# Two weights sent earlier, and the first stage ordered by a list per engine

**Profiler page.** One profiled execution on the slowest core, in us unless ns is written; L12 is line 12 of the kernel. 1 busy time (PEld: TensorE's weight loads), 2 busy tenths in 40 slices (PEclk: granted clock), 3 DMA queues, 4 the chain that ended last, 5 costly groups with the idle time before them and its releaser, 6 DMA issues.

```text
span 304.8 us, 7187 instructions; the slowest of 8 cores (300.6 to 304.8 us)
## 1 busy us (share of the span) xinstructions
PE 280.7 (92%) x1906; PEld 262.4 (86%) x1906; DVE 229.4 (75%) x617; ACT 123.7 (41%) x282; POOL 167.3 (55%) x316
## 2 busy tenths in 40 slices
PE   8499888889897999999999999999999998999992
PEld 7498658789897999999999999999989876789771
DVE  1587578987977688797796797697978787877565
ACT  3355865655032224414404205214142477564441
POOL 3154858787787686756746846437202034551073
PEclk9979999999998899999999999999999999999998
DMA  6999941000000000000000000000000000011001
GB/s 153 305 273 125 310 151 77 3 0 2 2 3 0 1 2 0 4 0 2 1 2 1 4 0 0 3 0 2 2 2 0 1 3 0 2 35 37 1 11 60
DMA packets 5702, 12.06 MB, mean 40 GB/s; under 512 B 800, under 2 KB 2976, under 8 KB 5536
## 3 DMA queue, kind: packets, MB, share of 16 engines
q1 hardware_dynamic: 5664, 11.61, 14.1%
HBM read 10.56 MB, written 1.05 MB: 38 GB/s over the span
## 4 chain that ended last, share of the span: by engine, by line
PE 63%; DVE 9%; issue 8%; POOL 7%; DMA 5%; SPq 3%; ACT 2%; DVEq 1%; POOLq 0%; ACTq 0%
PE b_X L106 26%; PE b_F L106 14%; PE c_S L106 7%; DMA x<-x_in 5%; PE c_Y L106 3%; PE c_T L1855 3%; DVE x L1822 2%; POOL b_rstd L1001 2%; DVE b_acc L1364 1%; SPq L283 1%; PE b_X L1478 1%; PE a_kvp L584 1%; PE b_X L1480 1%; PE b_X L1479 1%; PE c_T L106 1%
## 5 line engine op out<-in xcount | busy, mean ns | idle before, releaser
L106 PE MATMUL b_X<-w_lo,b_h2T_hi 128*128 128x384 f32 x224 | 71.7, 320 | 2.8 <-DVE b_acc L1364 2.6
L106 PE MATMUL b_X<-w_hi,b_h2T_hi 128*128 128x384 f32 x224 | 69.7, 311 | 0.0
L106 PE MATMUL b_X<-w_hi,b_h2T_lo 128*128 128x384 f32 x224 | 69.4, 310 | 0.0
L1364 DVE SCALAR_TENSOR_TENSOR b_acc<-b_X,b_mask,b_acc 128x384 f32<-128x384 f32 x112 | 59.7, 546 | 9.3 <-ACT b_acc L1169 5.1
L106 PEld LDWEIGHTS b_X<-w_lo,b_h2T_hi 128*128 128x128 f32 x224 | 42.6, 190 | 4.6 <-issue 4.2
L106 PEld LDWEIGHTS b_X<-w_hi,b_h2T_hi 128*128 128x128 f32 x224 | 42.6, 190 | 0.2
L106 PEld LDWEIGHTS b_X<-w_hi,b_h2T_lo 128*128 128x128 f32 x224 | 42.6, 190 | 0.0
L1731 POOL TENSOR_TENSOR x<-x,c_term 128x256 f32<-128x256 f32 x24 | 17.7, 737 | 23.9 <-ACT c_term L1771 21.5
L1141 ACT ACTIVATE b_u<-x,b_negmur,b_rstd 128x256 f32<-128x256 f32 x14 | 7.7, 594 | 33.3 <-POOL b_negmur L1032 33.3
L999 POOL TENSOR_SCALAR b_ve<-b_mv 128x2 f32<-128x2 f32 x24 | 6.3, 262 | 26.6 <-DVE b_mv L1248 25.2
L1001 POOL TENSOR_TENSOR b_rstd<-b_ve,minus_half 128x2 f32<-128x2 f32 x24 | 18.2, 757 | 3.6
(11 more groups left out here) (296 smaller groups left out, 864.0 us busy)
## 6 DMA issues: line engine op xcount, KB each, us to landing
x<-x_in SPq DMA_DIRECT2D x3, 512.0 KB, 9.5
raw_early<-Wkvq SPq DMA_DIRECT2D x4, 384.0 KB, 20.6
w_raw<-Wkvq SPq DMA_DIRECT2D x4, 384.0 KB, 12.7
w_raw<-xT_in SPq DMA_DIRECT2D x2, 512.0 KB, 11.2
wo_raw<-Wo SPq DMA_DIRECT2D x1, 1024.0 KB, 4.9
out<-x SPq DMA_DIRECT2D x4, 256.0 KB, 2.5
a_xT<-xT_in SPq DMA_DIRECT2D x2, 256.0 KB, 4.4
x<-x_in SPq DMA_DIRECT2D x2, 256.0 KB, 6.7
```

The source lines that it names most:

```text
L106: last = eng.matmul(out, a, b, start=(begin and i == 0), stop=(end and i == n - 1))
L1364: dve.scalar_tensor_tensor(out=acc[:, b % 2, i, 0:w], in0=expert_bank(k)[:, 0:w], scalar=mask[:, b % 2, i, e:e + 1], in1=acc[:, b % 2, i, ...
```

**Timings so far.**

- time, median of 3 runs: 305.62 us (305.29 to 305.68)
- profiled execution, its own time: 306.37 us
- its span on the slowest core (core 4): 304.8 us
- spans of the 8 cores: 300.6 to 304.8 us
- busy share: TensorE, VectorE, GpSimd, ScalarE: 92%, 75%, 55%, 41%
- chain that ended last, by engine: TensorE 63%, VectorE 9%, GpSimd 7%, DMA 5%
- moved by transfers, whole span: 12.06 MB

**Computes.**

```python
# setup: x [4, 2048, 256]; HEADS = 8; E = 8 experts; D = 128
def attn(x):                                   # x is the layer norm of the input
    q = (x @ Wq).reshape(B, L, 8, 32)
    feat = elu(q) + 1                          # queries and keys
    KV = einsum('nshd,nshv->nhdv', feat, q / L)
    Z = 1 / (einsum('nlhd,nhd->nlh', feat, feat.sum(axis=1)) + 1e-6)
    msg = (einsum('nlhd,nhdv,nlh->nlhv', feat, KV, Z) * L).reshape(B, L, 256) @ Wm
    x = x + layernorm(msg, g1, b1)
    return x + layernorm(relu(msg @ W1) @ W2, g2, b2)
def ffn(x):                                    # x is the layer norm of the stream
    logits = l2norm(x) @ l2norm(sim, axis=0) - sigmoid(gates)
    m = logits > 0, or the top 2 where no logit is
    r = softmax(where(m, relu(logits), -1e9))
    q, k, v = (einsum('tc,ecd,te->td', x, W, m) for W in (q_proj, k_proj, v_proj))
    o = causal_softmax(q k^T / sqrt(128)) v    # one sequence per batch
    return einsum('td,edc,te->tc', o, o_proj, m * r)
x = x + attn(norm(x)); x = x + ffn(norm(x))    # norm without gain or bias
```

**Patch.** SyncE sends Wm and W1 directly behind the rows of block 0 instead of ahead of the rows of block 3; sim and the gates follow the rows of block 3; g1, g2, b1 and b2 come as one vector of 1024 numbers in one transfer instead of four. The first stage is cut into named steps and every engine has a list for it; project_q, values_keys, split_high and the statistics become steps of half a block each. A step `name:b:k` is half k of block b. fold_weights:0 turns Wm, fold_weights:1 and :2 are the two products with W1. Each step keeps its waits, and gets those that the old order had made needless. The lists of the second and third stage (PE_START to POOL_END, PE_ATTEND to POOL_ATTEND) have the same steps in a new order, which is left out here.

```diff
+PE_FIRST = """project_q:0:0 project_q:0:1 project_q:1:0 project_q:1:1 fold_weights:0 values_keys:0:0 values_keys:0:1
+    project_q:2:0 project_q:2:1 project_q:3:0 sim_norms project_q:3:1 values_keys:1:0 values_keys:1:1 fold_weights:1
+    values_keys:2:0 values_keys:2:1 turn_features values_keys:3:0 values_keys:3:1 fold_weights:2 turn_kv den
+    fold_gw:0 fold_gw:1 turn_scaled key_sums fold_g"""
+DVE_FIRST = """split_near:0:0 stats_of:0:0 centre_wq wq_low stats_of:0:1 moments:0 split_near:0:1 split_near:1:0 split_near:1:1
+    stats_of:1:0 stats_of:1:1 negatives:0:0 negatives:0:1 moments:1 features:0:0 features:0:1 stats_of:2:0
+    split_near:2:1 stats_of:2:1 stats_of:3:0 negatives:1:0 split_near:3:1 moments:2 sim_square negatives:1:1
+    stats_of:3:1 features:1:0 features:1:1 moments:3 sim_sum negatives:2:0 negatives:2:1 features:2:0 features:2:1
+    negatives:3:0 negatives:3:1 features:3:0 features:3:1 sim_split key_column masked_kv key_heads w2_low kvT_copy
+    den scaled_features gw_low:0 gw_low:1 f_low g_low"""
+ACT_FIRST = """split_high:0:0 wq_high split_high:0:1 split_high:1:0 split_high:1:1 scaled_queries:0:0 scaled_queries:0:1
+    exps:0:0 exps:0:1 split_high:2:0 base:0 split_high:2:1 split_high:3:0 split_high:3:1 scaled_queries:1:0
+    fold_copy:0 exps:1:0 scaled_queries:1:1 base:1 exps:1:1 scaled_queries:2:0 scaled_queries:2:1 exps:2:0 exps:2:1
+    scaled_queries:3:0 scaled_queries:3:1 gate_exp exps:3:0 exps:3:1 w2_high fold_copy:1 high_weights:0
+    features_turned fold_copy:2 gw_high:0 gw_high:1 f_high key_sums g_high"""
+POOL_FIRST = """triangle row_scales:0 order_tables base_scales:0 row_scales:1 split_low:2 base_scales:1 split_low:3 row_scales:2
+    row_scales:3 sim_norm sigmoid key_diagonal:0 key_diagonal:1 bias_sum base_scales:2 base_scales:3"""
...
+        def run(text, steps):
+            for name, _, parts in plan(text):
+                steps[name](*parts)
...
                     sp.dma_start(xT(b)[:, :, part], t["xT_in"][:, b, :, part]).then_inc(xT_in[b][k], 16)
-                if b == NB - 1:
-                    sp.dma_start(wm[:, :, :], t["Wm"]).then_inc(wm_in, 16)
-                    sp.dma_start(w1[:, :, :], t["W1"]).then_inc(w1_in, 16)
                 for k in range(n):
                     part = slice(b * TILES + k * TILES // n, b * TILES + (k + 1) * TILES // n)
                     sp.dma_start(x[:, part, :], t["x_in"][:, part, :]).then_inc(x_in[b][k], 16)
                 if b == 0:
-                    sp.dma_start(sim[:, :, :], t["sim"]).then_inc(sim_in, 16)
-                    sp.dma_start(gates[:, 0, :], t["gates"].partition_broadcast(P)).then_inc(sim_in, 16)
+                    sp.dma_start(wm[:, :, :], t["Wm"]).then_inc(wm_in, 16)
+                    sp.dma_start(w1[:, :, :], t["W1"]).then_inc(w1_in, 16)
+            sp.dma_start(sim[:, :, :], t["sim"]).then_inc(sim_in, 16)
+            sp.dma_start(gates[:, 0, :], t["gates"].partition_broadcast(P)).then_inc(sim_in, 16)
             sp.dma_start(w2_raw[:, :, :], t["W2"]).then_inc(w2_in, 16)
-            for dst, name in ((t["g1b"], "g1"), (t["g2b"], "g2"), (b1b, "b1"), (b2b, "b2")):
-                sp.dma_start(dst[:, :], t[name].partition_broadcast(P)).then_inc(vec_in, 16)
+            sp.dma_start(t["vectors"][:, :], t["norms"].partition_broadcast(P)).then_inc(vec_in, 16)
...
+            def stats_of(b, k):
+                p = b % 2
+                dve.wait_ge(x_in[b][min(k, len(x_in[b]) - 1)], 16)
+                dve.wait_ge(mv_ready.sem, mv_ready.at(b - 2))
+                for i in (2 * k, 2 * k + 1):
+                    dve.bn_stats(stats[:, p, i, :], x[:, b * TILES + i, :]).then_inc(st_ready.sem, 1)
             def moments(b):
                 p = b % 2
-                for i in range(TILES):
-                    if i % 2 == 0:
-                        dve.wait_ge(x_in[b][min(i // 2, len(x_in[b]) - 1)], 16)
-                    dve.bn_stats(stats[:, p, i, :], x[:, b * TILES + i, :]).then_inc(st_ready.sem, 1)
                 dve.wait_ge(scale_steps.sem, scale_steps.at(b - 2))
...
-            for b in range(NB):
-                for bank in range(2):
-                    negatives(b, bank)
-                for bank in range(2):
-                    features(b, bank)
-                if b + 2 < NB:
-                    split_near(b + 2, 1)
-                    moments(b + 2)
-                if b == 0:
-                    dve.wait_ge(gate_pe, 1)
-                    dve.tensor_copy(simn[:, 0, :], misc[0][:, 0:E]).then_inc(gate_dve, 1)
...
+            def sim_square():
+                dve.wait_ge(sim_in, 32)
+                dve.tensor_tensor(simsq[:, :, :], sim[:, :, :], sim[:, :, :], ALU.mult).then_inc(sim_squared, 1)
+            def sim_sum():
+                dve.wait_ge(gate_pe, 1)
+                dve.tensor_copy(simn[:, 0, :], misc[0][:, 0:E]).then_inc(gate_dve, 1)
...
-            project_q(0)
-            sim_norms()
-            project_q(1)
-            values_keys(0)
-            project_q(2)
-            fold_weights(0)
-            values_keys(1)
-            project_q(3)
-            values_keys(2)
-            fold_weights(1)
-            turn_features()
-            values_keys(3)
-            fold_weights(2)
...
-    "g1": [C], "b1": [C], "g2": [C], "b2": [C], "Wkvq": [P, 2 * E * W3], "Wo": [P, E * C],
+    "norms": [4 * C], "Wkvq": [P, 2 * E * W3], "Wo": [P, E * C],
```

More of the change, by code:

```diff
@@ L322, in gpsimd, with triangle, order_tables @@
             pool.wait_ge(consts, 16)
[L324 to L337, removed]
+            def triangle():
+                corner = t["bias"][:, 0:P]
+                pool.memset(corner, 0.0).then_inc(bias_steps, 1)
+                pool.memset(t["csum"][:, :, :], 0.0).then_inc(bias_steps, 1)
+                pool.wait_ge(bias_steps, 2)
+                pool.affine_select(out=corner, in_=corner, compare_op=ALU.is_ge, fill=MASKED, base=0,
+                                   pattern=[[-1, P]], channel_multiplier=1).then_inc(bias_steps, 1)
+            def order_tables():
+                after = t["after"]
+                pool.memset(after[:, :, :], 1.0).then_inc(tables, 1)
+                pool.wait_ge(tables, 1)
+                pool.affine_select(out=after[:, :, :], in_=after[:, :, :], compare_op=ALU.is_gt, fill=0.0, base=0,
+                                   pattern=[[-1, E], [1, E]], channel_multiplier=0).then_inc(tables, 1)
+                for e in range(E):
+                    pool.memset(t["beaten"][:, :, e, E:E + 1], float(e)).then_inc(tables, 1)
             def row_scales(b):
@@ L379, in gpsimd, with sim_norm @@
[L379 to L384, removed]
-        def vector(dve):
+            def sim_norm():
+                pool.wait_ge(gate_dve, 1)
+                pool.tensor_tensor(simn[:, 1, :], simn[:, 0, :], t["half"][:, 0:E], ALU.pow).then_inc(gate_pool, 1)
+                pool.wait_ge(gate_pool, 1)
+                pool.tensor_scalar(simn[:, 0, :], simn[:, 1, :], NORM_EPS, None, ALU.max).then_inc(gate_pool, 1)
+                pool.wait_ge(gate_pool, 2)
+                pool.tensor_tensor(simn[:, 2, :], simn[:, 0, :], t["minus_one"][:, 0:E], ALU.pow).then_inc(gate_pool, 1)
@@ new lines, in key_diagonal, with sigmoid @@
+            def key_diagonal(half):
+                pool.wait_ge(ks_steps, 1)
+                pool.tensor_scalar(ksdiag[:, half, :], ident[:, :], kscol[:, half:half + 1], None, ALU.mult).then_inc(ks_diag, 1)
+            def sigmoid():
+                pool.wait_ge(gate_act, 1)
+                pool.tensor_scalar(gates[:, 0, :], gates[:, 1, :], 1.0, None, ALU.add).then_inc(gate_pool, 1)
+                pool.wait_ge(gate_pool, 4)
+                pool.tensor_tensor(t["sig"][:, :], gates[:, 0, :], t["minus_one"][:, 0:E], ALU.pow).then_inc(gate_pool, 1)
@@ L449, in vector @@
[L449 to L455, removed]
@@ L463, in vector, with centre_wq @@
[L463 to L467, removed]
-                              ALU.mult).then_inc(fz_ready, 1)
-            for half in range(2):
+            def centre_wq():
+                dve.wait_ge(wq_sum, 1)
+                dve.scalar_tensor_tensor(out=wq_raw[:, :, :], in0=misc[0][:, 0:C].unsqueeze(1).to_broadcast([P, 2, C]), scalar=-1.0 / C,
+                                         in1=wq_raw[:, :, :], op0=ALU.mult, op1=ALU.add).then_inc(wq_split, 1)
@@ new lines, in w2_low, with key_column, masked_kv @@
+            def w2_low():
+                dve.wait_ge(w2_split, 1)
+                dve.tensor_tensor(t["w2_lo"][:, :, :], w2_raw[:, :, :], t["w2_hi"][:, :, :].bitcast(F32), ALU.subtract).then_inc(w2_split, 1)
+            def key_column():
+                dve.wait_ge(kv_read.sem, kv_read.at(NB - 1))
+                dve.tensor_copy(kscol[:, :].unsqueeze(2), kvp[:, :, P:V1]).then_inc(ks_steps, 1)
+            def masked_kv():
+                dve.wait_ge(kv_read.sem, kv_read.at(NB - 1))
+                dve.wait_ge(consts, 16)
```

(223 more changed lines are left out.)

210 lines of the change are left out of this document (75 added, 135 removed).

**Estimate beforehand.** The prediction took the first stage as bound by transfers until the last rows land, then by a chain of short steps. Its sum: 305.6 - 1.4 + 0.5 - 0.2 = 304.5 us, range 301.8 to 307.2 in 8 of 10 cases.

**Effect.** The kernel now needs 0.62% less time.

The changed kernel takes 303.89 us (median of 4 runs, 303.75 to 304.31), the kernel before 305.65 us beside it. The ratio is 0.9938, with a 95% interval of 0.9909 to 0.9967: 1.9 us (1.0 to 2.8) faster.

A forecast was written before the change was run, and what follows sets the result against it.

The forecast's parts named there:

- the later lists: Second and third stage: the lists there are only reordered, which was given 0.2 us of gain.
- work that moves behind the rows of block 3: First stage: block 1's VectorE and TensorE work moves behind block 3's landing, partly filling TensorE's wait; charged 0.5 us.
- The 1.4 us for the product of W1: First stage: W1 product ahead of block 2 fills TensorE's 1.41 us wait for block 2's features; 1.4 us off.
- Transfers set the pace up to the landing of the last rows: First stage: transfers bound it until x block 3 lands at 27.93 us; VectorE loses only 0.90 us before 28.
- The strongest way to a slower kernel: First stage: ScalarE and VectorE held at block 3 while block 1 is ready, W1 product gaining nothing; about 307.2 us.

**Why the prediction was right, and in which steps it was wrong.**

The total was right: 304.5 us forecast, 303.89 measured, faster as forecast. That was luck: the sum behind it was wrong in both parts, and the errors cancelled. The prediction had the first stage 0.9 us shorter and the rest 0.2; the runs have the first stage 1.8 us longer and the rest 3.1 shorter, as means of the cores.

- **Main cause of the outcome.** The kernel is faster because of the new order of the second and third stage, whose lists the diff above leaves out. With these lists alone in the kernel before, the time was 302.0 us by its ratio of 0.9881 (0.9800 to 0.9963), and the mean span of the cores fell from 301.96 to 298.85 us. From the first matmul of the second stage to the end 255.0 us passed instead of 258.1. The prediction gave the later lists 0.2 us, as they were only reordered; they gave 3.1. It had not looked for a wait that they could remove. One was in the page before: TensorE's expert products idled 2.8 us, 2.6 of them until VectorE's sums b_acc; with the new lists alone 0.8 is left. New waits came in exchange, and TensorE's idle time in that stretch fell by 1.4 us in all, so which steps made the rest of the gain stays open. Where it was made is shown: the new lists of the first block alone took the stretch to 256.65 us, half of the gain, and most of the other half comes where the last block of the second stage passes into the attention.
- **The first stage became slower, not faster.** I had put it at 0.9 us of gain: 1.4 off for filling a wait of TensorE with the product of W1, 0.5 on for work that moves behind the rows of block 3. With the first stage and the transfers changed alone, the mean span rose by 1.8 us (303.10 to 304.51 against 301.24 to 303.11) and the time came to 306.5 us (ratio 1.0030, 0.9998 to 1.0063).
- **The 1.4 us for the product of W1 was not earned.** In the kernel before the wait lay at 30.5 to 31.9 us on the slowest core. In the changed kernel TensorE has half the projection of block 3 and the products of block 1 still to do at that time; on its slowest core TensorE runs without a gap from 26.16 to 41.8 us, and the product is in that row at 34.37 us, with no wait to fill.
- **"Transfers set the pace up to the landing of the last rows" failed.** I had read it from the chain of the slowest core, where VectorE idled 0.90 us for these rows, and had taken this for all that it loses before 28 us. On the same core it had idled 2.51 us for block 1, whose turned rows ScalarE splits first:

```profile
13.90 1.29 DVE L403 TENSOR_TENSOR kT_lo<-a_xT,kT_hi 128x512 fp32r<-128x512 f32 x2 [2.51 <-ACT kT_hi L488]
```

On five of the other cores the chain left the transfers at block 1; on core 0 it ran from the rows of block 0 through VectorE's work on all four blocks. Landing late at block 1 therefore moved everything: with Wm and W1 sent early and nothing else changed, block 1's split began at 14.93 instead of 12.00 us, the mean span rose by 2.55 us and the kernel was slower (ratio 1.0063, 1.0028 to 1.0097), though the rows of block 3 landed at 25.0 us instead of 24.6. 768 KB (786 thousand bytes) stood in front of block 1, and 2.93 us for them are 268 GB/s, an estimate; the cores moved 254 to 316 GB/s from 8 to 22 us in that run. The Trainium skill, "DMA: Bandwidth & Descriptors", section Queues, rings and completion order, says that on each DMA engine descriptors are consumed in ring order; the trace agrees: the split of block 1 begins 2.93 us later.
- **A cost that I had not seen.** VectorE's new list takes the first statistics of x ahead of the centring of Wq, so that the first projection starts at 12.30 us instead of 9.13 as a mean. With that order put back in the changed kernel the mean span fell from 300.77 to 299.79 us and the time to 302.4 us (ratio 0.9896, 0.9837 to 0.9956).
- **The strongest way to a slower kernel had the right mechanism.** It was that block 1, though ready, is held behind block 3. In the changed kernel it is: on core 2 the projection of block 1 ended at 22.7 us, but ScalarE scales its queries only at 25.03, behind its split of the rows of block 3, which landed at 23.80; on cores 4 and 5 VectorE's statistics of block 3 stand on the chain, ahead of the negatives of block 1 and of the split that the next projection waits for. With Wm and W1 put back ahead of block 3 in the changed kernel, the second stage began no earlier and the mean span stayed at 300.84 us against 300.77: VectorE then waited for the rows of block 3 until 26.11 us on core 0 and took block 1 up behind them. It was charged with 0.5 us, and the 307.2 us given for this way don't follow from its terms: about 4 us in series behind 305.4 would be 309.4. What it costs by itself was not measured, since that order was not undone alone.

**What to carry to other kernels.**

A chain of waits belongs to one core; before a stage is called bound by a transfer, see whether the other cores show the same release, and what the engine lost before it, because here one core's 0.90 us hid a chain through block 1 and VectorE. When a diff reorders everything, cut it at a time that every core shows, such as the first matmul of the next stage, and compare the stretches before and behind it: here that gave +2.6 and -3.5 us from the two traces alone, and runs with each part alone gave +1.8 and -3.1. One trace each is not enough for tenths: the same first stage put that mark at 46.35 us in one trace and at 45.12 in another. A step that waits for a late transfer should not stand ahead of ready work on the same engine. The Trainium skill, "Perfetto Trace Analysis", section Optimization Strategy, advises finding the gaps of the engine that matters within each regime, and what blocks it. The trace agrees in part: the 2.6 us for b_acc were such gaps, on an engine 92% busy, and 1.8 of them went, but new gaps came in exchange.

**What the runs showed that I had not expected.**

A late start came with a lower clock. On core 2 the changed kernel's TensorE was idle for 6.88 us ahead of the first projection, and then had a granted clock of 0.55 between 14 and 20 us: that is the lower level, 1.2 GHz, for most of it. There a projection matmul started every 0.21 us; with the clock back at 1.00, at 2.4 GHz, every 0.12. With Wq centred first the same core had 1.00 from 8 to 14 us and 0.78 from 14 to 20, behind its later wait for block 1. Each row has a stretch, its length, TensorE's busy us and count, the granted clock, the share of the DMA engines and GB/s, first of the changed kernel, then with Wq first:

```profile
8.00:14.00 6.00, 0.00 (x0) 0.88 0.94 259
14.00:20.00 6.00, 5.41 (x28) 0.55 0.99 340
```

```profile
8.00:14.00 6.00, 3.72 (x30) 1.00 1.00 308
14.00:20.00 6.00, 2.39 (x11) 0.78 1.00 336
```
